# A Strassen-Winograd quad with its sixth product issued fourth

**Trace summary.** How to read it: one execution, slowest core, us unless ns; L and a number is a source line. 1 busy time by engine, 2 the same in 40 slices (tenths; PEclk the granted TensorE clock), 3 DMA queues, 4 the chain that set the end, 5 groups by cost and what they waited for, 6 DMA issues and landing times.

```text
span 3556.2 us, 53333 instructions; the slowest of 8 cores (3518.4 to 3556.2 us)
## 1 busy us (share of the span) xinstructions
PE 3355.1 (94%) x15296; PEld 1509.2 (42%) x15296; DVE 2008.7 (56%) x2632; ACT 1264.3 (36%) x2143; POOL 1985.4 (56%) x1535
## 2 busy tenths in 40 slices
PE   3999999989999999999999999999999999999776
PEld 2444344434444444444444444444444444344333
DVE  7787667786444444444444444455363554746766
ACT  6445444433232333333232333333344323222332
POOL 5666445554565545545565555554554666867453
PEclk9999889999999999999999999999999999999988
DMA  7346655553444444443444444354353556657788
GB/s 252 130 140 185 169 168 169 158 197 104 140 126 123 119 131 137 121 131 112 142 125 125 119 131 134 119 163 177 131 190 125 214 203 234 243 207 278 211 239 231
DMA packets 176534, 582.56 MB, mean 164 GB/s; under 512 B 18560, under 2 KB 104832, under 8 KB 131712
## 3 DMA queue, kind: packets, MB, share of 16 engines
q1 hardware_dynamic: 151904, 524.35, 43.5%
q0 software_dynamic: 2048, 33.56, 6.1%
q10 hardware_dynamic: 22304, 21.26, 2.6%
HBM read 465.85 MB, written 180.36 MB: 182 GB/s over the span
## 4 chain that ended last, share of the span: by engine, by line
PE 80%; DMA 8%; DVE 6%; issue 3%; ACT 1%; SPq 1%; POOL 0%; DVEq 0%; ACTq 0%; POOLq 0%
PE ps L670 76%; DMA out<-f 3%; PE ps_s L619 2%; DVE bset L921 2%; DMA raw<-wj 1%; DMA f<-acc 1%; PE ps_s L624 1%; DMA wbf<-wdb 1%; DVE stats L1008 1%; DVE f L982 1%; DVE sl L1000 1%; DMA stg<-x 0%; DVE re L943 0%; DMA bset<-x 0%; PE ps_s L616 0%
## 5 line engine op out<-in xcount | busy, mean ns | idle before, releaser
L670 PE MATMUL ps<-bset,wring 128*128 128x512 bf16 x14336 | 3268.9, 384 | 71.2 <-DVE bset L921 36.5
L514 POOL TENSOR_TENSOR wring<-raw 128x512 bf16<-128x512 f32 x1280 | 1743.3, 1389 | 1266.6 <-PE ps L670 1082.0
L670 PEld LDWEIGHTS ps<-bset,wring 128*128 128x128 bf16 x14336 | 1414.3, 99 | 1819.3 <-issue 227.5
L859 ACT COPY stg<-ps 128x512 f32<-128x512 f32 x256 | 149.5, 584 | 1112.3 <-PE ps L670 1112.2
L1058 DVE TENSOR_TENSOR stg<-ps,stg 128x512 f32<-128x512 f32 x256 | 176.5, 689 | 580.3 <-PE ps L670 571.2
L1067 DVE TENSOR_TENSOR stg<-ps,stg 128x512 f32<-128x512 f32 x256 | 176.9, 691 | 281.1 <-PE ps L670 275.6
L812 ACT CAST wring<-raw 128x512 bf16<-128x512 f32 x512 | 284.5, 621 | 32.6 <-DMA raw<-wj 28.9
L1088 DVE TENSOR_TENSOR stg<-stg,ps 128x512 f32<-128x512 f32 x256 | 174.3, 681 | 139.5 <-PE ps L670 139.4
L529 POOL TENSOR_TENSOR f<-f,stg 128x512 f32<-128x512 f32 x96 | 127.9, 1343 | 212.3 <-DVE stg L1097 95.1
L800 ACT COPY raw<-ps_s 128x512 f32<-128x512 f32 x256 | 149.5, 587 | 269.9 <-PE ps_s L624 249.6
L1105 DVE TENSOR_TENSOR stg<-ps,stg 128x512 f32<-128x512 f32 x240 | 165.1, 688 | 142.0 <-PE ps L670 142.0
(11 more groups left out here) (70 smaller groups left out, 1313.2 us busy)
## 6 DMA issues: line engine op xcount, KB each, us to landing
raw<-wj SPq DMA_DIRECT2D x192, 1024.0 KB, 6.1
acc<-f SPq DMA_DIRECT2D x48, 1024.0 KB, 4.2
wdb<-wd POOLq DMA_DIRECT2D x64, 512.0 KB, 6.5
y<-yst SPq DMA_DIRECT2D x256, 128.0 KB, 2.2
wbf<-wdb SPq DMA_DIRECT2D x64, 512.0 KB, 6.8
bset<-y SPq DMA_DIRECT2D x32, 1024.0 KB, 9.4
f<-acc SPq DMA_DIRECT2D x32, 1024.0 KB, 6.0
z<-zhl SPq DMA_DIRECT2D x64, 256.0 KB, 4.2
```

What stands on the lines that cost most here:

```text
L514: s_ws.inc(e.tensor_tensor(wring[j % 2][:, w * 1024 + u * 512:w * 1024 + (u + 1) * 512], raw[u][:, a * 512:(a + 1) * 512], raw[u][:, b * 5 ...
L670: ins = e.matmul(bank(n, role)[:], wring[j % 2][:, w * 1024 + k * 128:w * 1024 + (k + 1) * 128], b5d[:, b, h, k, :], start=(first and k == ...
```

**Timings so far.**

| what | value |
| --- | --- |
| times of three runs | 3547.49, 3559.67, 4125.63 us (median 3559.67) |
| the profiled execution's own time | 3557.83 us |
| its span, slowest core (core 1); all cores | 3556.2 us; 3518.4 to 3556.2 us |
| mean granted TensorE clock, all cores | 0.976 to 0.986 |
| PE busy | 3355.1 us (94%) |
| DVE, ACT, POOL busy | 2008.7 us (56%), 1264.3 us (36%), 1985.4 us (56%) |
| chain that ended last | PE 80%, DMA 8%, DVE 6%, issue 3% |
| line 670 (the matmuls of the quads) in that chain | 76% |
| line 921 (`build`) in that chain | 2% |

**Task.**

```python
xn = layernorm(x)                                   # x: (8, 2048, 2048), one 2048 x 2048 matrix per core
q, k, v = xn @ Wq.T + bq, xn @ Wk.T + bk, xn @ Wv.T + bv
kv = cumsum((elu(k) + 1) * v, axis=tokens)
s = ((elu(q) + 1) * kv * 128 ** -0.5) @ Wo.T + bo
z = fwht(xn * SU_ug) / 64                           # Walsh-Hadamard transform over 2048
y = silu(z @ W_gate.T * (Wscale_g * 64)) * (z @ W_up.T * (Wscale_u * 64))      # 8192 wide
g = silu((fwht(y * SU_dp) / 64) @ W_down.T * (Wscale_dp * 64))
out = x + s * g
```

**Modification.** The seven products are issued in another order: the sixth (weights 6, activations 5, bank role 3) comes fourth, and the three that add to banks come behind it. The waits on semaphores, the order in which the weight sums are made and the order in which the tiles of bset are loaded for a new stage follow it. The joins go q, r, c22, c11 on VectorE, each at the product count that now completes it. The multiplication that ends the epilogue of a Q quad becomes a function `context` of its own, put behind c11 for result 21. The operand sums of the second half (`BUILD`, pieces with h = 1) are made in slots up to a quad earlier, and the pieces of tile 5 come before those of tile 6.

```diff
@@ -34,12 +34,13 @@
 
 
 
-STEPS = [(0, 3, 0, True), (1, 4, 1, True), (2, 2, 2, True), (3, 1, 0, False),
-         (4, 0, 1, False), (5, 6, 2, False), (6, 5, 3, True)]
-
-BUILT = {0: 2, 1: 4, 2: 6, 5: 8, 6: 10}
-
-WSUMS = [(2, 0, 3, False), (3, 0, 1, False), (4, 2, 3, False), (5, 1, 3, True), (6, 2, 0, True)]
+STEPS = [(0, 3, 0, True), (1, 4, 1, True), (2, 2, 2, True), (6, 5, 3, True),
+         (3, 1, 0, False), (4, 0, 1, False), (5, 6, 2, False)]
+STEP_OF = {w: s for s, (w, _b, _r, _f) in enumerate(STEPS)}
+
+BUILT = {0: 2, 1: 4, 2: 6, 3: 8, 6: 10}
+
+WSUMS = [(2, 0, 3, False), (6, 2, 0, True), (3, 0, 1, False), (4, 2, 3, False), (5, 1, 3, True)]
 
 
 FIRST = [0, 24, 88, 96, 104, 112, 120, 128]
@@ -427,7 +428,7 @@
                     src = lambda c, half: (z_d if f == 1 else ctx_d)[h, c, half]
                 else:
                     src = lambda c, half: y_d[h, c][:, (f - 3) * 8192 + half * 4096:(f - 3) * 8192 + (half + 1) * 4096]
-                for b, half, c, step in ((1, 1, 1, 3), (0, 0, 0, 4), (6, 1, 0, 5), (5, 0, 1, 6)):
+                for b, half, c, step in ((5, 0, 1, 3), (1, 1, 1, 4), (0, 0, 0, 5), (6, 1, 0, 6)):
                     e.wait_ge(s_mm.h, 7 * last + step + 1)
                     e.dma_start(b5d[:, b, h].rearrange("p k t -> p (k t)"), src(c, half)).then_inc(s_bl[(b, h)].h, 16)
 
@@ -510,7 +511,7 @@
                     e.wait_ge(s_s2e.h, 8 * (j - J_D) + 4 * u + 4)
                 for w, a, b, sub in WSUMS:
                     if j >= 2 and u == 0:
-                        e.wait_ge(s_mm.h, 7 * last_quad(j - 2) + w + 1)
+                        e.wait_ge(s_mm.h, 7 * last_quad(j - 2) + STEP_OF[w] + 1)
                     s_ws.inc(e.tensor_tensor(wring[j % 2][:, w * 1024 + u * 512:w * 1024 + (u + 1) * 512],
                                              raw[u][:, a * 512:(a + 1) * 512], raw[u][:, b * 512:(b + 1) * 512],
                                              op=ALU.subtract if sub else ALU.add))
@@ -645,8 +646,8 @@
                             e.wait_ge(s_b0.h, 4 * (h + 1))
                         elif s <= 2:
                             e.wait_ge(s_b2.h, 8 * (h + 1) + s - 2)
-                        elif s >= 5:
-                            e.wait_ge(s_b0e.h, 4 * h + 2 * (s - 4))
+                        elif s in (3, 6):
+                            e.wait_ge(s_b0e.h, 4 * h + (2 if s == 3 else 4))
                     elif n - 2 * h in FIRST_QUAD and s in BUILT:
                         e.wait_ge(s_bb.h, 20 * (FIRST_QUAD[n - 2 * h] - 1) + 10 * h + BUILT[s])
                     if s == 0:
@@ -657,15 +658,15 @@
                     elif s == 2 and n >= 1:
                         e.wait_ge(s_q.h, n)
                         wait_done(e, 12, n - 1)
-                    elif s == 3:
-                        e.wait_ge(s_m3.h, n + 1)
-                    elif s == 4:
-                        e.wait_ge(s_w.h, n + 1)
-                    elif s == 5:
-                        e.wait_ge(s_v.h, n + 1)
-                    elif s == 6 and n >= 1:
+                    elif s == 3 and n >= 1:
                         e.wait_ge(s_r.h, n)
                         wait_done(e, 21, n - 1)
+                    elif s == 4:
+                        e.wait_ge(s_m3.h, n + 1)
+                    elif s == 5:
+                        e.wait_ge(s_w.h, n + 1)
+                    elif s == 6:
+                        e.wait_ge(s_v.h, n + 1)
                     for k in range(8):
                         ins = e.matmul(bank(n, role)[:], wring[j % 2][:, w * 1024 + k * 128:w * 1024 + (k + 1) * 128],
                                        b5d[:, b, h, k, :], start=(first and k == 0), stop=(k == 7),
@@ -880,11 +881,11 @@
                 final(n - 1, 2)
                 if n % 4 == 2:
                     wcast(nxt, 1)
-                epilogue(n, 12)
                 evacuate(n, 4)
                 final(n - 1, 3)
+                epilogue(n, 12)
+                evacuate(n, 5)
                 epilogue(n, 21)
-                evacuate(n, 5)
                 evacuate(n, 6)
             for t in range(4):
                 final(NQ - 1, t)
@@ -896,11 +897,11 @@
             BUILD = {(-2, 3): (0, 0), (-2, 4): (0, 1), (-2, 5): (0, 2), (-2, 6): (0, 3),
                      (-1, 2): (0, 4), (-1, 3): (0, 5), (-1, 4): (0, 6), (-1, 5): (0, 7),
                      (0, 2): (0, 8), (0, 3): (0, 9), (0, 5): (1, 0), (0, 6): (1, 1),
-                     (1, 2): (1, 2), (1, 3): (1, 3), (1, 4): (1, 4), (1, 5): (1, 5),
-                     (2, 1): (1, 6), (2, 2): (1, 7), (2, 3): (1, 8), (2, 4): (1, 9)}
-
-            BSUMS = ((3, 5, 1, ALU.subtract), (4, 6, 0, ALU.subtract), (2, 0, 1, ALU.add), (6, 6, 1, ALU.add),
-                     (5, 5, 0, ALU.add))
+                     (1, 1): (1, 2), (1, 2): (1, 3), (1, 3): (1, 4), (1, 4): (1, 5), (1, 5): (1, 6),
+                     (1, 6): (1, 7), (2, 1): (1, 8), (2, 2): (1, 9)}
+
+            BSUMS = ((3, 5, 1, ALU.subtract), (4, 6, 0, ALU.subtract), (2, 0, 1, ALU.add), (5, 5, 0, ALU.add),
+                     (6, 6, 1, ALU.add))
 
             def build(n, s):
                 for first, f in FIRST_QUAD.items():
@@ -915,7 +916,7 @@
                         e.wait_ge(s_bl[(6, h)].h, 16 * f)
                         e.wait_ge(s_bl[(0, h)].h, 16 * f)
                     elif piece >= 6:
-                        e.wait_ge(s_bb.h, 20 * (f - 1) + 10 * h + (4 if piece < 8 else 2))
+                        e.wait_ge(s_bb.h, 20 * (f - 1) + 10 * h + (2 if piece < 8 else 4))
                     ks = slice(4 * (piece % 2), 4 * (piece % 2) + 4)
                     c = lambda a: b5d[:, a, h, ks].rearrange("p k t -> p (k t)")
                     s_bb.inc(e.tensor_tensor(c(b), c(a0), c(a1), op=op))
@@ -942,13 +943,6 @@
                     dst = tile if k == "k" else re[i % 3][:]
                     s_phi.inc(e.scalar_tensor_tensor(dst, src, b1, re[i % 3][:], op0=ALU.add,
                                                      op1=ALU.max))
-                    if k == "q":
-                        m = 4 * QQ[n] + PLACE[p]
-                        e.wait_ge(s_phi.h, i + 1)
-                        e.wait_ge(s_scan.h, s_scan.n)
-                        if m >= 2:
-                            e.wait_ge(s_ctxd[m % 2].h, 16 * (m // 2))
-                        s_ctx.inc(e.tensor_tensor(ctxst[m % 2][:], re[i % 3][:], tile, op=ALU.mult))
                 elif k == "v":
                     et = 2 * (j // 3) + half
                     e.wait_ge(s_phi.h, s_phi.n)
@@ -970,6 +964,20 @@
                     wait_prev(e, n, p)
                     s_pd.inc(e.tensor_tensor(dst, dst, src, op=ALU.add))
 
+            def context(n, p):
+                if n < 0 or kind(n) != "q":
+                    return
+                half = p // 10 - 1
+                c = 2 * half_of(n) + (p % 10 - 1)
+                tile = f16[:, half * 2048 + c * 512:half * 2048 + (c + 1) * 512]
+                i = 4 * EQ[n] + PLACE[p]
+                m = 4 * QQ[n] + PLACE[p]
+                e.wait_ge(s_phi.h, i + 1)
+                e.wait_ge(s_scan.h, s_scan.n)
+                if m >= 2:
+                    e.wait_ge(s_ctxd[m % 2].h, 16 * (m // 2))
+                s_ctx.inc(e.tensor_tensor(ctxst[m % 2][:], re[i % 3][:], tile, op=ALU.mult))
+
             def scan(n, half):
                 if n < 0 or kind(n) != "v":
                     return
@@ -1031,7 +1039,7 @@
                 s_b0.inc(e.tensor_tensor(c(3), c(5), c(1), op=ALU.subtract))
 
             def sums0_last(h, i):
-                b, a = ((6, 1), (5, 0))[i // 2]
+                b, a = ((5, 0), (6, 1))[i // 2]
                 f = lambda b: b5d[:, b, h, 4 * (i % 2):4 * (i % 2) + 4].rearrange("p k t -> p (k t)")
                 if i == 0:
                     e.wait_ge(s_xr.h, 32 * (h + 1))
@@ -1068,42 +1076,45 @@
                 z_low(n, 1)
                 if n >= 1:
                     epilogue(n - 1, 11)
+                    context(n - 1, 11)
                 build(n, 1)
                 if n >= 1:
                     epilogue(n - 1, 22)
+                    context(n - 1, 22)
                 final(n - 1, 0)
                 build(n, 2)
                 if n == 1:
                     for i in range(4):
                         sums0_last(1, i)
-                e.wait_ge(s_mm.h, 7 * n + 4)
+                final(n - 1, 1)
+                build(n, 3)
+                e.wait_ge(s_mm.h, 7 * n + 5)
                 if n >= 2:
                     wait_done(e, 11, n - 2)
                 s_q.inc(e.tensor_tensor(qb[n % 2], mw[n % 2], bank(n, 0)[:], op=ALU.subtract))
-                final(n - 1, 1)
                 scan(n - 1, 0)
-                build(n, 3)
-                e.wait_ge(s_mm.h, 7 * n + 5)
+                final(n - 1, 2)
+                build(n, 4)
+                e.wait_ge(s_mm.h, 7 * n + 6)
                 e.wait_ge(s_v.h, n + 1)
                 s_r.inc(e.tensor_tensor(vr[n % 2], vr[n % 2], bank(n, 1)[:], op=ALU.subtract))
```

(21 more changed lines are left out.)

**Forecast.** TensorE was taken to bound the kernel; with no matmul removed, only waits could be given back. The terms -28 - 5 - 10 + 10 + 1 summed to -32 us, giving 3528 us, range 3503 to 3557.

**After the run.** The kernel now needs 1.1% less time.

The changed kernel takes 3513.82 us (median of 4 runs, 3511.74 to 3516.29); the ratio to the kernel before is 0.9888, 95% interval 0.9869 to 0.9908: faster by 1.1%, inside the forecast range and within 2%.

A forecast was written before the change was run, and what follows sets the result against it.

The forecast's parts named there:

- Operand sums: First quads of the second half: about three quarters of the 36.5 us of waits on a new stage's operand sums go, -28 us.
- slow matmuls: Behind waits for operand sums, 16 matmuls took 4.90 us against 3.65 at mean pace; fewer waits save perhaps 5 us.
- m3 and w: Products adding to banks come one step later behind copy m3 and sum w; half of 6.6 + 13.2 us goes, -10 us.
- Result 21: K, V and Q quads: r's bank is wanted four products (7.3 us) after r is made, where there were eight; +10 us.
- The end: At the kernel's end c11 comes a step later, with its accumulation behind it: +1 us.
- The rival: VectorE late with r, result 21, c11 in most of 48 K, V, Q quads: 72 us, sum +40, 3600 us; no own chance.

**Why the prediction was right, and where its sum was not.**

Forecast: 3528 us, -32 us. Measured: 3513.8 us against 3555.5 us, ratio 0.9888; when both kernels were run again, 3515.2 us against 3545.6 us, ratio 0.9912. The total came out near, but of its five terms only the first two were right. The other three (-10, +10 and +1 us) add up to +1 us; the new order of the products did cost 1 us on top of the earlier slots (3514.2 to 3515.2 us), but through other waits, so that this agreement is luck.

**Main cause.** The change gains because the last operand sums of a new stage are finished before the product that reads them. With only the slots of these sums moved, and the old order of the products, the kernel took 3514.2 us against 3545.6 us for the kernel before on the same chip (ratio 0.9909, 0.9879 to 0.9940), which is the whole gain. With the slots put back and the rest of the change kept it took 3560.2 us (ratio 1.0045).

**Operand sums, forecast -28 us, and -5 us of slow matmuls behind them.** Right, in mechanism and nearly in size. PE's wait for them, mean of the eight cores, fell from 35.5 to 12.3 us in the whole change and to 12.7 us with the slots alone, and moving the slots alone made the kernel 31 us faster. What is left is not where the forecast looked: it put all these waits into the first quads of the second half, but on the slowest core before, 5.6 of the 36.5 us fell in quads 48, 176 and 224, of the first half, whose slots did not move. After the change quad 48 alone waits 4.2 to 4.4 us, and quad 242, of the last part, 3.1 to 6.4 us (cores 1, 3 and 5). In the output projection and the first three parts of the down projection two waits of about 1.5 and 2.9 us went away, and each of these stages got 5 to 8 us shorter. On core 3 the first part of the down projection went from 213.6 to 207.6 us: 4.3 us are the two waits, and 1.7 us are 3.4 us at half the granted clock behind them, which are gone too. Over all quads, one minus the granted clock times its duration fell from 43 us (mean of cores 2 to 7; cores 0 and 1 had 160.8 us at 0.81 besides) to 34.5 us with the slots alone; not all of it is lost time, since PE stands still in some of it. VectorE works its instructions off in order: in quad 210 before, the ninth and tenth pieces of the sums (begun at 2827.01 and 2829.82 us) stood behind q (2826.41 us), r (2828.62 us) and result 12 (2829.22 us) of the quad that read them. The Trainium skill, page "TensorE: Matmul & The Clock Gate", section "Architectural detail: the array is 16× 32×32, not 1× 128×128", calls the queues of VectorE and ScalarE strictly first in, first out, and the trace agrees by these starts.

**m3 and w, forecast -10 us of 19.8.** This step failed. The waits themselves fell more than forecast, mean of the cores from 25.1 to about 4 us, and brought nothing in all, because other waits of the same quads grew. The idle time of PE in the K, V and Q quads, by the product it stood before (six cores with complete records, us for all 48 quads, the start of the kernel aside), shows it:

```
product         1st             2nd  3rd   4th   5th    6th   7th    sum
before   (base)               0.0  5.1   4.4  10.5    5.1   1.1
after    base + 9.3           0.0  9.1   1.3   3.4   10.6   0.0    + 7.7
```

What left the fourth and fifth product, 10.2 us, came back at the first (weight casts), third (result 12) and sixth (side matmuls for z), 18.8 us. The reading that fits the weight casts is that the waits for m3 and w were slack in a loop that VectorE, ScalarE and the loads hold together, so that PE meets its partners later in the loop instead. For the sixth product this is not shown. One such exchange, core 3: before, PE waits in quad 12, and the load of raw weights is issued at 255.44 us,

```profile
255.75 2.29 PE L670 MATMUL ps<-bset,wring 128*128 128x512 bf16 x8 [2.45 <-DVE stg L1058]
```

```profile
261.43 0.62 ACT L812 CAST wring<-raw 128x512 bf16<-128x512 f32 x1 [3.27 <-DMA raw<-wj]
```

and after, that wait is gone, PE is at quad 13 sooner, and the cast is not:

```profile
257.39 0.38 SPq L322 DMA_DIRECT2D raw<-wj  x1
```

```profile
263.95 0.62 ACT L813 CAST wring<-raw 128x512 bf16<-128x512 f32 x1 [6.78 <-DMA raw<-wj]
```

```profile
265.34 5.96 PE L671 MATMUL ps<-bset,wring 128*128 128x512 bf16 x16 [4.63 <-ACT wring L813]
```

The third product of quad 11 starts at 236.29 us before and at 238.10 us after, so the load is issued 19.2 and 19.3 us behind it, at the same point of the loop. With that load taken ahead of the stores in its queue, the wait for casts fell from 16.9 to 6.5 us, the idle time before the third product rose from 9.1 to 16.5 us, and the stage stayed as long (680.2 us).

Of the 4.0 us that the third product gained, 3.0 are no exchange but a direct cost of the new order. They are one wait, in quad 47 for result 12 of quad 46: 3.3 us before, 6.3 us after (mean of the same six cores), 3.5 us with the slots alone and 6.0 us with the order alone. In quad 46 one operand sum of the coming stage stood behind the join q and now stands ahead of it, and result 12 comes behind q and r. Core 3 before, then after:

```profile
730.58 0.67 DVE L1082 TENSOR_TENSOR stg<-stg,ps 128x512 f32<-128x512 f32 x1
...
734.26 5.30 PE L670 MATMUL ps<-bset,wring 128*128 128x512 bf16 x16 [3.80 <-DVE f L955]
```

```profile
758.43 2.28 DVE L922 TENSOR_TENSOR bset<-bset 128x2048 bf16<-128x2048 bf16 x1
760.63 0.68 DVE L1094 TENSOR_TENSOR stg<-stg,ps 128x512 f32<-128x512 f32 x1
...
764.32 5.87 PE L671 MATMUL ps<-bset,wring 128*128 128x512 bf16 x17 [6.00 <-DVE f L949]
```

L1082 and L1094 are q, L955 and L949 make result 12.

**Result 21, forecast +10 us because its bank is wanted four products after r instead of eight.** The size was near by luck, the reason wrong. The stage of the K, V and Q quads did get longer, by 12.7 us (19 us when the changed kernel was run again), with either set of slots (663.2 to 678.2, and 665.5 to 677.8 us), so the order does it. But PE stood before the fourth product, which waits for result 21, for only 1.3 us in all; before, the seventh product waited for it, and the 1.1 us there were for a side matmul. The loss is the waits above, and the clock: the waits of the stage are as many as before (24 and 25 on each core), but those over 3 us went from 1.7 to 4.2 on each core, and behind longer ones more matmuls were slow. Windows on core 3, behind the wait of 2.45 us before and over the one of 4.63 us after (length, then busy us and instructions of PE, its weight loads, DVE, ACT and POOL, then granted clock, DMA share, GB/s):

```profile
257.10:260.50 3.40, 3.40 (x10) 1.21 (x9) 2.79 (x5) 1.07 (x3) 0.00 (x0) 0.50 0.78 295
```

```profile
263.30:270.10 6.80, 4.76 (x12) 1.77 (x13) 2.86 (x5) 4.24 (x7) 6.14 (x5) 0.50 0.57 179
```

Summed over the stage, one minus the granted clock times its duration is about 8 us before (median of cores 2 to 7) and about 14 us after. 7.7 us of idle time and some 6.5 us of clock, part of which falls into the waits and counts twice, make 14 us, beside the 12.7 us measured. In the last part of the down projection PE stands for 5.2 us before the fourth product, 2.1 us for result 21 and 3.1 us for an operand sum that is late even in its earlier slot; that stage nevertheless takes 7 to 8 us less with the new order (270.5 to 263.4, and 274.1 to 265.7 us), which makes up for about half of the loss. Why it does was not tried.

**The end, forecast +1 us.** Wrong in sign: the time from the last quad matmul to the end went from 21.4 to 18.8 us. The cores spread from 18.2 to 25.5 us before and from 14.7 to 22.9 us after, so little hangs on it.

**The rival, 3600 us, by VectorE late with r, result 21 and c11 in most K, V and Q quads, at 1.5 us each.** It did not come. The stage lost 12.7 us, 0.26 us a quad.

**What to carry to other kernels.**

Work that an in-order engine does for a coming stage should be queued before the joins of the quad that reads it, not between them; moving eight such instructions a stage by one or two slots was worth 31 us of 3546, with no instruction removed. Nor should it stand ahead of a join that the next products already wait for: in quad 46 that made a wait of 3.3 us one of 6.3 us. A wait that disappears is a gain only if nothing else is due at the same point of the loop: before counting it, ask what PE meets next, and whether that arrives at a fixed time. A change in two parts is best run as a square (neither, each, both), stage by stage, for here a forecast of the right total hid a part that was worth nothing.

**What the runs showed of the hardware.**

TensorE's granted clock had three levels here. Full, 2.4 GHz, is the rule: 42 matmuls in 9.29 us in a quad of the down projection, (9.29 - 0.38) / 41 = 217 ns each. Half, 1.2 GHz, follows waits: the two stretches shown above are 3.4 and 6.8 us long. The section "Wait — 56ns, not 53.3ns?" of the page "TensorE: Matmul & The Clock Gate" of the Trainium skill has 215.7 ns for such a matmul at the full clock, and the trace agrees.

The third, 0.8125, came once, for 160.8 us at the same time on cores 0 and 1, in one of six profiles. The same page of the Trainium skill, section "Seeing it yourself", says that the whole die goes to 13/16 once three of its cores run dense matmuls and stays there as long as the load lasts. In this profile all eight cores did, 94% busy on the slowest, and cores 2 and 3 of that die stayed at full clock (1.00 in the same 160.8 us); for the six profiled executions the measurement decides against it.

A core of a single profile can thus be about 25 us long for a reason that the change does not touch: the two cores with the stretch needed 686.8 and 691.9 us for a stage that took the others 661.5 to 670.0 us. The stage times of all cores show that, the span of the slowest does not.
